# Two attention layers: the last batch divided in place by VectorE, two banks for its output products, and the moments of twelve tiles made during that batch

### Which function is being tuned?

```python
x = x + _L0_xattn_ref(_layernorm(x, axis=-1), ctx_2048, ctx_2048, ...)   # rotary, softmax, Wm
x = x + _L0_ffn_ref(_layernorm(x, axis=-1), ...)       # top 6 of 64 experts, and a shared one
x = x + _L1_xattn_ref(_layernorm(x, axis=-1), ctx_2048, ...)
x = x + _L1_ffn_ref(_layernorm(x, axis=-1), ...)       # top 2 of 8 gates on one common product
```

### What was edited?

For the last batch the way by DRAM is left out. DVE divides each quad's sums in u in place (`divide`: a shuffle that spreads the denominators over the 32 rows of a head, a reciprocal of 128x512, a multiply), at s = 8, 9 and 13 and once after the steps. SP copies the 16 sum rows of each head from u into rfull (`store_last`, four copies per quad; for the last quad two from SP and two from ACT), and o0 and o1 read rfull. Their first halves come before the fillers (now 12), their second halves after, in two banks, misc and the first of st. ACT's `sums_out` of the last two quads waits for the copies out of the buffer that it overwrites.

The moments of tiles 0 to 11 are made in the last batch from s = 1 on (`moments_to_follow`). The following block normalises tile 0 first and then makes the statistics of the last two tiles and the moments of the last four (`rest_at_once`). All `Moments` are made once in `program`. In the mixture the ten memsets now stand one behind each of the first ten tiles' scatters, and PE waits for them ahead of the experts. The loads of x share two semaphores instead of four: the statistics of batches 2 to 7 wait for all six loads.

```diff
--- before.py
+++ after.py
@@ -43,6 +43,8 @@
+SETTLED = TILES - 2 * CT
@@ -81,7 +83,7 @@
         self.X, self.mem, self.x = X, mem, x
-        self.x_in = [ctx.enter_context(nc.semaphore(f"x_in{n}")) for n in range(B // 2)]
+        self.x_in = [ctx.enter_context(nc.semaphore(f"x_in{n}")) for n in range(2)]
@@ -89,10 +91,10 @@
             sp.dma_start(self.X[:, CT * b:CT * (b + 1), :], self.x[b].rearrange("(t p) n -> p t n", p=128))\
-              .then_inc(self.x_in[b // 2], 16)
+              .then_inc(self.x_in[b // 2 > 0], 16)
     def stats_on_vector(self, dve, i):
-        dve.wait_ge(self.x_in[i // (2 * CT)], 32)
+        dve.wait_ge(*((self.x_in[0], 16 * 2) if i < 2 * CT else (self.x_in[1], 16 * (B - 2))))
         return dve.bn_stats(self.mem["stats"][:, i, :], self.X[:, i, :])
@@ -210,8 +212,17 @@
-def attention(nc, tag, dram, X, mem, scale, rows, collected, start_on_pool=None):
+    def rest_at_once(self, dve, X):
+        stats_chained = self.mem["stats_chained"]
+        stats_chained.engine = dve
+        for i in range(TILES - CT, TILES):
+            stats_chained.begin(dve.bn_stats(self.mem["stats"][:, i, :], X[:, i, :]))
+        stats_chained.done()
+        self.at_once(dve, 1, slice(SETTLED, TILES))
...
+def attention(nc, tag, dram, X, mem, scale, rows, collected, norm, following, start_on_pool=None):
@@ -270,7 +281,6 @@
         bo_set = sem("bo_set")
-        stats_chain = sem("stats_chain")
         qf_set = sem("qf_set")
@@ -288,6 +298,7 @@
         rfull_in = sem("rfull_in")
+        divided = sem("divided")
         att_set = sem("att_set")
@@ -355,7 +366,6 @@
-        norm = Moments(nc, ctx, tag, mem, TILES, rows.runs)
         if collected:
@@ -378,6 +388,20 @@
+        def place_last(engine, quad, heads):
+            for j in heads:
+                at = 64 * (quad % 2) + HD * j
+                engine.dma_start(rfull[at:at + HD, quad // 2, :], u[quad % 2][32 * j:32 * j + HD, :])\
+                      .then_inc(last_in(quad), 16)
+        def last_in(quad):
+            return (values_in, rfull_in)[quad % 2]
+        def last_value(quad):
+            return 32 * (B - 1) + 64 * (quad // 2 + 1)
@@ -412,6 +436,15 @@
+            def store_last(quad):
...
+                sp.wait_ge(divided, quad + 1)
+                own(sp)
+                if quad == 0:
+                    sp.wait_ge(att_set, 2 * (B - 1))
+                place_last(sp, quad, range(2 if quad == QUADS - 1 else QUAD))
@@ -485,15 +518,14 @@
                         load_reciprocals(b - 1)
-                    if s in (5, 9, 13):
+                    if s in (5, 9, 13) and b < B - 1:
                         store_values(QUADS * b + quad - 1)
+                    if s in (9, 10, 13) and b == B - 1:
+                        store_last((9, 10, 13).index(s))
...
                 body(b)
-            store_values(QUADS * B - 1)
-            load_values(B - 1)
-            store_reciprocals(B - 1)
-            load_reciprocals(B - 1)
+            store_last(QUADS - 1)
@@ -531,10 +563,13 @@
                 elif name[0] == "o":
-                    if c == 0:
+                    if b == B - 1:
+                        for quad in range(2 * c, 2 * c + 2):
+                            pe.wait_ge(last_in(quad), last_value(quad))
+                    elif c == 0:
                         pe.wait_ge(att_set, 2 * (b + 1))
                     t = int(name[1])
-                    mm = pe.matmul(bank[:], wo[:, c, 128 * t:128 * (t + 1)], att[:, c, :],
+                    mm = pe.matmul(bank[:], wo[:, c, 128 * t:128 * (t + 1)], (rfull if b == B - 1 else att)[:, c, :],
                                    start=(c == 0), stop=(c == CT - 1))
@@ -671,10 +706,11 @@
             pe.wait_ge(*evacuated(*last_unit))
-            keep_warm(misc, 20, N)
-            for t in range(CT):
-                for c in range(CT):
-                    unit_half((f"o{t}", B - 1), c)
+            for c in range(CT):
+                if c == 1:
+                    keep_warm(st[:, 1, :], 12, N)
+                for t in range(CT):
+                    product(f"o{t}", B - 1, (misc, st[:, 0, :])[t], c)
@@ -740,7 +776,9 @@
                 act.wait_ge(pv_done, MT * (q + 1))
-                if q >= 2:
+                if q >= QUADS * (B - 1) + 2:
+                    act.wait_ge(last_in(q % 2), last_value(q % 2))
+                elif q >= 2:
                     act.wait_ge(u_stored[q % 2], 32 * (q // 2))
@@ -760,6 +798,9 @@
             sums_out(QUADS * B - 1)
+            act.wait_ge(divided, QUADS)
+            own(act)
+            place_last(act, QUADS - 1, range(2, QUAD))
@@ -809,7 +850,8 @@
-            stats_chained = Chain(dve, stats_chain)
+            stats_chained = mem["stats_chained"]
+            stats_chained.engine = dve
@@ -868,7 +910,7 @@
             moments = iter(())
-            def unit_out(unit):
+            def unit_out(unit, bank=misc):
                 if unit is None:
@@ -877,12 +919,12 @@
                     dve.wait_ge(o_made, 2 * b + t + 1)
-                    dve.scalar_tensor_tensor(X[:, CT * b + t, :], misc[:], bo_all[:, t:t + 1], X[:, CT * b + t, :],
+                    dve.scalar_tensor_tensor(X[:, CT * b + t, :], bank[:], bo_all[:, t:t + 1], X[:, CT * b + t, :],
                                              ALU.add, ALU.add).then_inc(x_set, 1)
...
                 dve.wait_ge(x_set, CT * b + t + 1)
-                dve.bn_stats(mem["stats"][:, CT * b + t, :], X[:, CT * b + t, :])
+                stats_chained.begin(dve.bn_stats(mem["stats"][:, CT * b + t, :], X[:, CT * b + t, :]))
@@ -891,10 +933,30 @@
+            def divide(quad):
+                q = QUADS * (B - 1) + quad
+                dve.wait_ge(u_set, q + 1)
+                own(dve)
+                if quad == 0:
+                    dve.wait_ge(parts_set, 4 * B)
+                else:
+                    dve.wait_ge(divided, quad)
+                chain(dve.stream_shuffle(wide[:], u[q % 2][:], [HD + n % HD for n in range(2 * HD)]))
+                chain(dve.reciprocal(wide[:], wide[:]))
+                dve.tensor_tensor(u[q % 2][:], u[q % 2][:], wide[:], ALU.mult).then_inc(divided, 1)
+            def moments_to_follow():
+                stats_chained.done()
+                yield from following.parts(dve, 0, slice(0, SETTLED))
...
                 s, gs = g % STEPS, g + LEAD
+                if b == B - 1 and s == 1:
+                    moments = moments_to_follow()
                 if collected and s == 1 and b + 2 < B:
@@ -913,15 +975,15 @@
                     moments_of(b - 2, 1)
+                if b == B - 1 and s in (8, 9, 13):
+                    divide((8, 9, 13).index(s))
...
             moments_of(B - 2, 1)
-            invert(B - 1)
+            divide(QUADS - 1)
             for t in range(CT):
-                unit_out((f"o{t}", B - 1))
-            for t in range(CT):
-                moments_of(B - 1, t)
+                unit_out((f"o{t}", B - 1), (misc, st[:, 0, :])[t])
@@ -1013,10 +1075,9 @@
                 body(b)
-            scale_values(B - 1)
...
-def mixture(nc, d, X, mem):
...
+def mixture(nc, d, X, mem, norm):
@@ -1101,9 +1162,8 @@
-        norm = Moments(nc, ctx, "m0", mem, TILES, 1)
         ROUTE_OPS = 21
-        CONSTS = 9
+        CONSTS, CLEARED = 7, 7 + RING + 2
         choices_f, tokens_f = choices[:].bitcast(F32), tokens[:].bitcast(F32)
@@ -1257,6 +1317,7 @@
+            pe.wait_ge(consts_set, CLEARED)
             pe.wait_ge(added, TILES + 1)
@@ -1336,8 +1397,6 @@
             chain = Chain(dve, route_chain)
-            norm.at_once(dve, 0, slice(0, TILES))
@@ -1405,12 +1464,13 @@
+            normalise(0, 0)
             chain(dve.memset(pp[:, E_N:E_N + 8], -1.0))
...
             chain(dve.tensor_copy(first_slot[:], first_slot_i[:]))
-            normalise(0, 0)
+            norm.rest_at_once(dve, X)
             over_tiles(dve, tile)
@@ -1457,13 +1517,7 @@
-            for r in range(RING):
-                last = pool.memset(w2[r][0:128 - REST, 1, :], 0.0)
-            last.then_inc(consts_set, 1)
-            for p in range(2):
-                last = pool.memset(hx[p][0:128 - REST, 1, :], 0.0)
-            last.then_inc(consts_set, 1)
+            noughts = [w[0:128 - REST, 1, :] for w in w2 + hx]
             pool.wait_ge(table_clear, 48)
@@ -1472,6 +1526,8 @@
                         bounds_check=SLOTS - 1, oob_is_err=False).then_inc(scattered, 16)
+                if t < len(noughts):
+                    pool.memset(noughts[t], 0.0).then_inc(consts_set, 1)
@@ -1491,7 +1547,7 @@
-def routed_sum(nc, d, X, mem, out):
+def routed_sum(nc, d, X, mem, norm, out):
@@ -1541,7 +1597,6 @@
-        norm = Moments(nc, ctx, "m1", mem, TILES, 1)
         GATE_OPS = 9
@@ -1750,13 +1805,16 @@
             mem[name] = ctx.enter_context(nc.semaphore(name))
+        mem["stats_chained"] = Chain(None, ctx.enter_context(nc.semaphore("stats_chain")))
+        norms = {tag: Moments(nc, ctx, tag, mem, TILES, runs)
```

(9 more changed lines are left out.)

### Where does the old version spend its time?

The page is one execution under the profiler, slowest core; times in us unless marked ns, Lnnn a source line. Parts: engine busy times, 40 slices in busy tenths (PEclk is TensorE's granted clock), DMA queues, the critical chain, the costliest instruction groups (busy, mean ns, idle before and its releaser), DMA issues. The chain is left out here.

```text
span 1772.3 us, 28220 instructions
## 1 busy us (share of the span) xinstructions
PE 1677.9 (95%) x9240; PEld 890.2 (50%) x9240; DVE 1064.3 (60%) x2324; ACT 857.2 (48%) x1650; POOL 749.1 (42%) x673
## 2 busy tenths in 40 slices
PE   9899999999996999699999978899999999997998
PEld 6333333333335887588888853333333333336664
DVE  5987888778815777122222248687888787813221
ACT  1376767677642433122222210467766767643443
POOL 5747565766001766311111137867666643000000
PEclk9899999999998999799999988899999999998999
DMA  8454555444218100499999957888778845214000
GB/s 200 79 104 93 113 111 98 96 99 97 68 44 283 38 28 22 144 350 351 349 353 349 321 165 161 155 147 162 143 162 149 151 94 97 68 44 155 0 0 12
DMA packets 123010, 250.59 MB, mean 141 GB/s; under 512 B 24723, under 2 KB 26131, under 8 KB 122517
## 3 DMA queue, kind: packets, MB, share of 16 engines
q1 hardware_dynamic: 92724, 189.61, 40.6%
q0 software_dynamic: 20480, 42.04, 11.6%
q10 hardware_dynamic: 9696, 17.57, 2.8%
HBM read 155.15 MB, written 42.64 MB: 112 GB/s over the span
## 5 line engine op out<-in xcount | busy, mean ns | idle before, releaser
L794 DVE TENSOR_REDUCE a1mx<-a1sc 128x1 f32<-128x512 f32 x512 | 331.0, 683 | 93.1 <-PE a1sc L552 92.4
L794 DVE TENSOR_REDUCE a0mx<-a0sc 128x1 f32<-128x512 f32 x512 | 327.6, 684 | 81.3 <-PE a0sc L552 80.8
L738 ACT ACTIVATE a0probs<-a0st 128x512 f32<-128x512 f32 x512 | 277.6, 594 | 149.3 <-PE a0st L573 147.0
L738 ACT ACTIVATE a1probs<-a1st 128x512 f32<-128x512 f32 x512 | 277.6, 594 | 147.1 <-PE a1st L573 144.1
L1251 PEld LDWEIGHTS m0wide<-m0gxT,m0w 128*128 128x128 f32 x1536 | 183.1, 193 | 31.8 <-issue 31.6
L1251 PE MATMUL m0wide<-m0gxT,m0w 128*128 128x128 f32 x1536 | 183.7, 277 | 1.7 <-ACT m0gxT L1304 1.7
L1480 POOL DMA_INDIRECT m0gx<-token_rows,m0tokens x64 | 60.7, 949 | 237.0 <-PE m0tp L1230 225.9
L587 PE MATMUL a1o_ps<-a1probs,a1vz 128*32 128x512 f32 x1024 | 137.3, 609 | 0.2 <-ACT a1probs L738 0.2
L587 PE MATMUL a0o_ps<-a0probs,a0vz 128*32 128x512 f32 x1024 | 137.2, 608 | 0.2 <-ACT a0probs L738 0.2
L573 PE MATMUL a1st<-a1qst,a1kst 49*128 49x512 f32 x512 | 130.2, 502 | 7.1 <-DMA a1qst<-a1mrow 7.0
L573 PEld LDWEIGHTS a1st<-a1qst,a1kst 49*128 49x128 f32 x512 | 48.6, 184 | 173.4 <-ACT a1probs L738 131.3
(11 more groups left out here) (255 smaller groups left out, 2686.5 us busy)
## 6 DMA issues: line engine op xcount, KB each, us to landing
m0w<-in_gate_up SPq DMA_DIRECT2D x64, 768.0 KB, 6.2
m0w<-in_down SPq DMA_DIRECT2D x64, 256.0 KB, 6.8
expert_rows<-m0eo ACTq DMA_DIRECT2D x64, 256.0 KB, 7.1
a0kst<-a0halves SPq DMA_DIRECT2D x96, 128.0 KB, 4.2
a1kst<-a1halves SPq DMA_DIRECT2D x96, 128.0 KB
a0qst<-a0halves SPq DMA_DIRECT2D x93, 128.0 KB, 4.5
a1qst<-a1halves SPq DMA_DIRECT2D x93, 128.0 KB, 5.5
a0scr_u<-a0u SPq DMA_DIRECT2D x32, 256.0 KB
```

What stands on the lines that cost most here:

```text
L738: nc.scalar.activation(probs[g % PROBS][:, 2 * pair + e, :], st[:, n % BANKS, :], ACT.Exp, scale=scale).then_inc(exp_set, 1)
L794: dve.tensor_reduce(mx[q % 2][:, col:col + 1], sc[:, sc_use[gs, j] % BANKS, :], AX.X, ALU.max, negate=True).then_inc(max_set, 1)
```

### What were the times without the change?

| | us |
|---|---|
| median of 3 runs | 1776.61 |
| lowest and highest | 1772.97, 1777.05 |
| the profiled execution | 1774.07 |
| its span | 1772.3 |
| a0, from the start to the first issue of m0 | 539.83 |
| m1, from its first issue to the end of the span | 169.9 |

### What did the forecast say?

PE is busy nearly throughout, so only its work outside the computation can go. From 1774.07 us: less 18.2 (tails), 5.8 (mixture's start), 0.7 (last layer's start), plus 0.8 and 0.3, is 1750.5; forecast 1751, range 1748 to 1754.

### Did it help?

New time over old: 0.9862, so faster.

The changed kernel took 1751.11 us (median; 1748.71 to 1754.07) against 1776.51 (1772.97 to 1777.05) beside it: a ratio of 0.9862, 95% interval 0.9842 to 0.9882, so 25.4 us less. The forecast was 1751.0. So each term is first read as a difference between two executions, and then held against the other kernels' traces.

What follows compares the result with a forecast made beforehand.

Steps and rivals of the forecast that it cites:

- four stretches named: The ends of both attention layers and the starts of the mixture and last layer, where time could come out.
- The tails, 18.2: Ends of both attention layers: next block begins 9.1 us sooner per layer, with fillers, not data, setting the end.
- What is moved ahead: Divisions of the first three quads and twelve tiles' moments, moved into the last batch: 0.8 us charged, for the moments.
- The mixture's start, 5.8: Start of the mixture: gate product waits for weights instead of DVE and starts 6.15 us earlier; 5.8 us less taken.
- give-back: After the gate product, up to 1.9 us more runs at half clock speed, returning 0 to 0.9 us.
- the holds I charged 0.3 for: In the mixture's routing, memsets among POOL's scatters hold DVE: cost 0 to 4.7 us, 0.3 taken.
- The last layer's start, 0.7: Start of the last layer: the first large weight leaves 0.9 us to gain; 0.7 less taken (0 to 0.9).
- the half microsecond that was put on top: A fifth of the 2.5 us by which the earlier kernel's median exceeded its profiled execution, added to the sum.
- The clock did not stay up: Rival: PE's clock stays up at the starts; one stage 1748 us, both 1746; chance 0.22 for one or both.
- Routing gave nothing back: Rival: in routing, DVE held by memsets or scatters behind them cost 3 to 5 us, 1754 to 1756; chance 0.10.
- a memset was held: Rival: each of ten memsets among the scatters waits 4.07 us, delaying the experts; 1785 us; chance 0.03.
- the tail did not keep its length: Rival: quads 0 and 1 aren't placed when the first halves want them, tail unchanged; 1768 us; chance 0.03.

Runs made afterwards that it cites:

- moments undone: The changed kernel with all 16 tiles' moments made at the start of the next block again; 1757.55 us, 0.9887 of the kernel before.
- tails only: The kernel before with only the new tails (division in place, two banks, 12 fillers), moments and memsets as before; 1760.38 us, ratio 0.9905.
- memsets only: The kernel before with one edit, the ten memsets behind the scatters of the first ten tiles; 1772.48 us, ratio 0.9976.
- combined kernel: The changed kernel with eight fillers instead of twelve in both tails and five filler products around tile 0's transposes in both mixtures; 1742.62 us, ratio 0.9808.

### Why was the prediction right?

**What bounds the kernel.** Right. All that was gained lies in three of the four stretches named, the two tails and the mixture's start.

**The tails, 18.2.** Right in size and cause: 9.18 and 9.15. The fillers, not the data, set the end. The mis-sized term is the reciprocal: 3.35 us of 128x512, where I took the upper bound of 4.36, since nothing hung on it. The copies landed at the low end of the 2.4 to 4.2 us taken: without fillers the products start 2.4 us after the second issue. So the data is there 8.8 us after the weighting and not 9.6 to 11.4. The spare is 3.3 us per layer and not 0.8 to 2.6. The term came out right, and the wide bound on the data hid that four fillers per layer were too many.

**What is moved ahead.** The first three divisions cost nothing that is seen: the third ended at 513.65, where 513.8 was worked out. For the moments I charged 0.8 in all. The first pair of profiles seems to agree (515.59 to 516.50), but it is scatter: over seven executions with the twelve moments in the last batch the first layer's last weighting ended at 514.67 to 516.50, mean 515.55, and over the four without (before, moments undone, tails only, memsets only) at 515.40 to 515.68, mean 515.56. The term is nothing in that layer. In the second layer the stretch from its first product is 528.4 to 530.6 us with them (the combined kernel, with its fall of the clock, left out) and 528.5 to 530.4 without.

**The mixture's start, 5.8.** The steps were right: weights next, gate product at T + 5.12 (T + 4.95 forecast), the clock at 0.50. The give-back was 0.83 and inside 0 to 0.9, of which I had taken only 0.35; so 5.15 at the su products, and 5.2 to 5.4 at the experts' first transposes. The scatters ended at T + 172.4 (T + 171.8 forecast), POOL caught up by tile 12, and the holds I charged 0.3 for are inside these 0.6.

**The last layer's start, 0.7.** The gate product gained 1.13, more than the 0.9 that I allowed. What failed is the size of the give-back, for which I had 0 to 0.9: at tile 1's transposes it has taken 0.83 in the first profile, and in the second, where the clock came back only 7.8 us after the gate product, all of the gain and 0.29 more (T + 13.70). From T to the end the two profiles show 0.2 less and 0.3 more than before. This term is nothing.

**The sum.** In the first profiled execution 20.2 us of span, in the second 22.8, for 23.6 forecast. The two starts fell short by 1.1 (5.2 and 0.2 for 5.8 and 0.7). The rest lies in long stretches where executions differ by 1 to 2 us: in the first pair the start by 0.9, the experts by 1.1 and the second attention by 1.6. The medians differ by 25.4. That the forecast met the median within 0.1 us is partly chance, since the half microsecond that was put on top and the scatter of both medians are larger.

**The rivals.** The clock did not stay up: the four short transposes did not hold it, and five filler products around them did; fewer were not tried. Routing gave nothing back, a memset was held for 0.2 us at the most (0.73 against 0.55), and the tail did not keep its length.

### What carries over to other kernels?

Where filler work covers a latency, bounding the latency from above tells that the fillers are enough, not that they are the right number: take them away once and read when the data lands, since each one too many is on the path. Two edits that take the same instruction off the path don't add up; after one, look again at what is late. A saving at the head of a pipelined stage is worth what is left of it at the stage's last tile.

### What did the hardware show that was not expected?

A reciprocal over 128x512 took 3.35 us where a multiply of the same shape took 0.69, and one of 128x64 0.545: 6.5 ns a column against 8.5, so it did not scale by columns from the short one.

PE's clock can fall in the middle of steady work. The windows of the combined kernel, in the second attention layer:

```profile
1408.00:1410.00 2.00, 1.54 (x12) 0.48 (x4) 2.00 (x4) 1.42 (x3) 1.92 (x2) 1.00 0.29 77
1410.00:1412.00 2.00, 1.88 (x6) 0.59 (x5) 2.00 (x6) 0.40 (x2) 0.34 (x1) 1.00 0.49 183
1412.00:1414.00 2.00, 1.91 (x9) 0.38 (x9) 2.00 (x8) 1.34 (x3) 0.34 (x1) 0.57 0.10 23
1414.00:1416.00 2.00, 2.00 (x12) 0.70 (x12) 0.42 (x3) 0.64 (x2) 1.84 (x3) 0.50 0.39 128
...
1418.00:1420.00 2.00, 2.00 (x9) 1.13 (x8) 1.12 (x3) 1.21 (x3) 1.90 (x3) 0.73 0.00 0
```

Ahead of it PE had waited twice for a row maximum, 0.46 and 0.20 us, within 2.5 us. The second profile of the changed kernel has the same two waits at the same place of the program (1411.99 and 1414.41, 0.45 and 0.21 us) with the clock at 1.00 throughout. At the clocks shown, and with the 0.50 of 1416 to 1418, this costs 0.86 + 1.0 + 1.0 + 0.54 = 3.4 us; from its first product to its last weighting that layer took 534.0 us, 528.4 to 530.6 in the other kernels. The kernel before had a smaller one (mean granted clock 0.91 from 1300 to 1320), after waits of 0.47 and 0.21 at another such pair. What decides whether it falls stays open; it can be one source of the 1 to 2 us by which executions of one kernel differ.
